# An attention and feed-forward layer on one core: q and k stored in HBM as they are stacked, and x brought in transposed

### What is the reference?

```python
def _L0_attn_ref(x, wq, wk, wv, wo):
    b, s, _ = x.shape
    q, k, v = (split into 16 heads of 16: x @ wq, x @ wk, x @ wv)
    q = _rope(q, THETA)
    k = _rope(k, THETA)
    scores = jnp.einsum('hbqd,hbkd->hbqk', q, k) * scale
    scores = jnp.where(causal, scores, -jnp.inf)
    attn = jax.nn.softmax(scores, axis=-1)
    o = jnp.einsum('hbqk,hbkd->hbqd', attn, v)
    return o.transpose(1, 2, 0, 3).reshape(b, s, D_V) @ wo

h = concatenate([x, -x]);  h = relu(s0 * h @ w(k0)) * 2
h = relu(s1 * h @ w(k1)) * 2;  h = s2 * h @ w(k2)        # w: +1 where k, else -1

x = _layernorm(x + attn(x));  x = _layernorm(x + ffn(x))
```

### What does the change do?

The stores of the q and k parts now write the scratch in the order of the stack (with repeated parts written as often as the stack needs them), six transfers for each 128 features in place of two; the columns of wq and wk are permuted on the host, and the tables with them, so that each row of a stack is one contiguous run for all four heads. A stack is then read with one transfer for q and one for k in place of six each. x is also handed in transposed (`xt`) and goes straight to `x_t`; the turning of x on TensorE, its copies on ScalarE and the copy of x to `x_res` on GpSimd are gone, and `x_res` is loaded directly. The units that held the turning of x take maxima like the others. The loads at the start are in a new order.

```diff
-Q_PARTS = (0, 1, 2, 0, 1, 0)
-K_PARTS = (0, 0, 0, 1, 1, 2)
-KR = HD * len(Q_PARTS)
+Q_RUNS = ((0, 3, 0), (3, 2, 0), (5, 1, 0))
+K_RUNS = ((0, 3, 0), (3, 2, 1), (5, 1, 2))
+KR = HD * 6
...
 MX_AT = (shares(TURN_AT[2] - TURN_LATER + 1 - MX_MLP, (0, 0, 3, 2, 3, 2, 2, 3, 3, 3, 3, 3))
-         + shares(MXB - 2 - TURN_AT[2] + TURN_LATER, (0, 2, 4, 0, 4, 4, 4, 4, 4, 0, 4, 4, 0)) + (0,) * (2 + NU))
+         + shares(MXB - 2 - TURN_AT[2] + TURN_LATER, (0, 2, 4, 4, 4, 4, 4, 4, 4, 0, 4, 4, 4)) + (0,) * (2 + NU))
 MX_AT_FIRST = (shares(TURN_AT[1] + 1 - MX_FIRST, (4, 4, 4, 4, 4, 4, 4))
-               + shares(MXB - 1 - TURN_AT[1] - 1, (4, 4) + (4, 4, 4, 0, 4, 4, 0, 4, 4) + (4, 4, 4, 0, 4, 4, 0))
+               + shares(MXB - 1 - TURN_AT[1] - 1, (4, 4) + (4, 4, 4, 0, 4, 4, 4, 4, 4) + (4, 4, 4, 0, 4, 4, 4))
                + (0,) * (2 + NU))
...
-            sp.dma_start(id_sb[:, :], ident).then_inc(id_in, 16)
-            sp.dma_start(x_in[:, :, :], x[0].rearrange("(t p) d -> p t d", p=P)).then_inc(x_loaded, 16)
+            sp.dma_start(x_t, xt[0].rearrange("(c p) n -> p c n", p=P)).then_inc(xt_loaded, 16)
...
             sp.dma_start(tri_sb[:, :], tri).then_inc(tables_in, 16)
+            sp.dma_start(id_sb[:, :], ident).then_inc(id_in, 16)
+            sp.dma_start(x_res[:, :, :], x[0].rearrange("(t p) d -> p t d", p=P)).then_inc(x_loaded, 16)
             sp.dma_start(w_o[:, :, :], wo.rearrange("(c p) n -> p c n", p=P)).then_inc(w_qkvo_in, 16)
...
-                sp.dma_start(scratch[n // 2, n % 2].rearrange("r p n -> p r n"), parts[:, n % 2, :, :])\
-                    .then_inc(stored[n % 2], 16)
+                for half in range(2):
+                    rows = parts[half * HG * HD:(half + 1) * HG * HD, n % 2, :, :]
+                    for r, m, part in (Q_RUNS, K_RUNS)[n % 2]:
+                        src = rows[:, part:part + m, :] if n % 2 == 0 else \
+                            rows[:, part, :].unsqueeze(1).to_broadcast([HG * HD, m, S])
+                        sp.dma_start(scratch[n // 2, n % 2, half, r:r + m].rearrange("r p n -> p r n"), src)\
+                            .then_inc(stored[n % 2], 16)
...
-                    for r in range(len(Q_PARTS)):
-                        src = scratch[c, qk, parts_of[r], row:row + HG * HD, :].rearrange("(j d) n -> d j n", d=HD)
-                        sp.dma_start(st[r * HD:(r + 1) * HD, buf, :, :], src).then_inc(stacked[buf], 16)
+                    sp.dma_start(st[0:KR, buf, :, :].rearrange("p j n -> p (j n)"),
+                                 scratch[c, qk, half].rearrange("r (d j) n -> (r d) (j n)", j=HG))\
+                        .then_inc(stacked[buf], 16)
...
-            def load_x(nxt):
-                sp.wait_ge(x_kept, nxt)
+            def load_x(b):
+
+                sp.wait_ge(res_done, b * T)
                 sp.sem_inc(sp_passed, 1)
-                sp.wait_ge(xt_mm, nxt * 2)
+                sp.dma_start(x_res[:, :, :], x[b].rearrange("(t p) d -> p t d", p=P)).then_inc(x_loaded, 16)
+
+            def load_xt(nxt, f):
+
+                sp.wait_ge(qk_mm, nxt * 4)
                 sp.sem_inc(sp_passed, 1)
-                sp.dma_start(x_in[:, :, :], x[nxt].rearrange("(t p) d -> p t d", p=P)).then_inc(x_loaded, 16)
+                if f is not None:
+                    sp.wait_ge(ff_mm, f * 40 + 40)
+                    sp.sem_inc(sp_passed, 1)
+                sp.dma_start(x_t, xt[nxt].rearrange("(c p) n -> p c n", p=P)).then_inc(xt_loaded, 16)
...
             def one(b, f, last=False):
                 stack(b, 0)
                 stack(b, 1)
+                if not first(b):
+                    load_x(b)
                 store_parts(b, 2)
                 store_parts(b, 3)
                 stack(b, 2)
-                if not last:
-                    load_x(b + 1)
                 max_rows(b, 0)
                 if f is not None:
                     store_out(f, 0)
                 max_rows(b, 1)
                 if f is not None:
                     store_out(f, 1)
+                if not last:
+                    load_xt(b + 1, f)
                 stack(b, 3)
...
-                        if ot or xt:
+                        if ot:
                             assert n == 0
...
-                            if ot:
-                                turn_o(b, g - 1)
-                            else:
-                                turn_x(b + 1, g - 1)
+                            turn_o(b, g - 1)
...
-                        if u == XT_UNIT and g in (1, 2) and not last:
-                            copy_xt(b + 1, g - 1)
...
-                pool.tensor_copy(x_res[:, :, :], x_in[:, :, :]).then_inc(x_kept, 1)
...
-            SWAP = [i ^ 1 for i in range(32)]
+            SWAP = [i ^ HG for i in range(32)]
...
-    row = np.arange(P) % HD
+    row = np.arange(P) // HG % HD
...
+    def feature_major(w):
+        w = np.asarray(w)
+        return np.ascontiguousarray(w.reshape(D, G, HG, HD).transpose(0, 1, 3, 2).reshape(D, D))
...
-        "wq": np.ascontiguousarray(L0_attn_wq),
-        "wk": np.ascontiguousarray(L0_attn_wk),
+        "wq": feature_major(L0_attn_wq),
+        "wk": feature_major(L0_attn_wk),
```

More of the change, by code:

```diff
@@ L40 @@
 SCALE = float(HD) ** -0.5
-Q_PARTS = (0, 1, 2, 0, 1, 0)
-K_PARTS = (0, 0, 0, 1, 1, 2)
-KR = HD * len(Q_PARTS)
+Q_RUNS = ((0, 3, 0), (3, 2, 0), (5, 1, 0))
+K_RUNS = ((0, 3, 0), (3, 2, 1), (5, 1, 2))
+KR = HD * 6
+STORED = 16 * 2 * len(Q_RUNS)
 KM = KR + 3
@@ L104 @@
 MX_FIRST = TURN_AT[0] + 6
-OT_UNIT, XT_UNIT = 3, 6
+OT_UNIT, SPLIT_UNIT = 3, 6
 def shares(total, weights):
@@ L144, in first, with build @@
     return isinstance(b, int) and b == 0
-def build(nc, x, wq, wk, wv, wo, k0, k1, k2, s0, s1, s2, cos, sin, ident, tri, out, scratch):
+def build(nc, x, wq, wk, wv, wo, k0, k1, k2, s0, s1, s2, cos, sin, ident, tri, xt, out, scratch):
     with ExitStack() as ctx:
@@ L177, in build @@
         w1_bias = sb("w1_bias", [P, 1], F32)
-        x_in = sb("x_in", [P, T, D], F32)
         x_res = sb("x_res", [P, T, D], F32)
@@ L227, in build @@
         x_loaded = sem("x_loaded")
-        x_kept = sem("x_kept")
-        xt_mm, xt_copied = sem("xt_mm"), sem("xt_copied")
+        xt_loaded = sem("xt_loaded")
         v_mm, v_copied = sem("v_mm"), sem("v_copied")
@@ L276, in stacked_value @@
         def stacked_value(b, g):
-            return b * 384 + 192 * (1 + (g == 3)) if STACK_OF[g] == 0 else b * 192 + 192
+            return b * 64 + 32 * (1 + (g == 3)) if STACK_OF[g] == 0 else b * 32 + 32
         block = ctx.enter_context(nc.Block())
@@ L305, in store_parts @@
                 sp.sem_inc(sp_passed, 1)
-                sp.dma_start(scratch[n // 2, n % 2].rearrange("r p n -> p r n"), parts[:, n % 2, :, :])\
-                    .then_inc(stored[n % 2], 16)
+                for half in range(2):
[5 more added lines that the diff above has]
+                            .then_inc(stored[n % 2], 16)
             def stack(b, g):
-                c, row, buf = g // 2, (g % 2) * HG * HD, STACK_OF[g]
+                c, half, buf = g // 2, g % 2, STACK_OF[g]
                 if g == 3:
@@ L318, in stack @@
                     sp.sem_inc(sp_passed, 1)
-                for qk, st, parts_of in ((0, q_st, Q_PARTS), (1, k_st, K_PARTS)):
-                    if row == 0:
-                        sp.wait_ge(stored[qk], b * 32 + 16 * c + 16)
+                for qk, st in ((0, q_st), (1, k_st)):
+                    if half == 0:
+                        sp.wait_ge(stored[qk], b * 2 * STORED + STORED * c + STORED)
                         sp.sem_inc(sp_passed, 1)
-                    for r in range(len(Q_PARTS)):
-                        src = scratch[c, qk, parts_of[r], row:row + HG * HD, :].rearrange("(j d) n -> d j n", d=HD)
-                        sp.dma_start(st[r * HD:(r + 1) * HD, buf, :, :], src).then_inc(stacked[buf], 16)
+                    sp.dma_start(st[0:KR, buf, :, :].rearrange("p j n -> p (j n)"),
+                                 scratch[c, qk, half].rearrange("r (d j) n -> (r d) (j n)", j=HG))\
+                        .then_inc(stacked[buf], 16)
             def max_rows(b, g):
@@ L383, in turn @@
                                  skip_group_check=True)
[L385 to L394, removed]
             def project_v(b, h):
@@ L399, in project_v @@
                     pe.wait_ge(v_copied, b * 2 + 1)
-                elif first(b):
-                    pe.wait_ge(xt_copied, 2)
-                else:
+                elif not first(b):
                     pe.wait_ge(exp_done, b * 72 - 1)
@@ L415, in project_qk @@
                     if n == 0:
-                        pe.wait_ge(xt_copied, b * 2 + 2)
+                        pe.wait_ge(xt_loaded, b * 16 + 16)
                         if not first(b):
@@ L601, in attention @@
                         ot = u == OT_UNIT and g > 0
-                        xt = u == XT_UNIT and g in (1, 2) and not last
                         if g == G - 1 and u == 0 and not last:
```

(31 more changed lines are left out.)

### Where does the old version spend its time?

One profiled execution on the slowest core, in us unless ns is written; L12 is line 12 of the kernel. 1 busy time (PEld: TensorE's weight loads), 2 busy tenths in 40 slices (PEclk: granted clock), 3 DMA queues, 4 the chain that ended last, 5 costly groups with the idle time before them and its releaser, 6 DMA issues.

```text
span 1973.9 us, 46284 instructions
## 1 busy us (share of the span) xinstructions
PE 1832.9 (93%) x19265; PEld 964.0 (49%) x19265; DVE 1411.2 (71%) x4350; ACT 848.6 (43%) x996; POOL 372.9 (19%) x366
## 2 busy tenths in 40 slices
PE   5699999899998999989999999989999899998898
PEld 3244555445554455545455454554555445554454
DVE  4786599665987569864898558976598766987334
ACT  1356422673226722366225643157422663236621
POOL 4211320221201311112211123012220231211100
PEclk9599999999999999999999999999999999999999
DMA  5620522205302043022332041320531204302000
GB/s 158 127 35 4 97 50 49 45 11 89 86 13 45 19 81 86 17 41 57 57 72 51 7 89 31 75 45 3 97 65 34 45 19 81 65 13 45 2 1 22
DMA packets 69856, 100.11 MB, mean 51 GB/s; under 512 B 13328, under 2 KB 32528, under 8 KB 69648
## 3 DMA queue, kind: packets, MB, share of 16 engines
q1 hardware_dynamic: 69648, 97.16, 24.7%
HBM read 62.79 MB, written 33.55 MB: 49 GB/s over the span
## 4 chain that ended last, share of the span: by engine, by line
PE 65%; DVE 15%; issue 6%; ACT 5%; DMA 4%; POOL 3%; SPq 2%; POOLq 0%; DVEq 0%; ACTq 0%
PE psum L505 18%; PE psum L475 18%; PE psum L577 8%; PE psum L464 6%; PE psum L491 5%; DVE mx L1030 5%; ACT region L767 4%; PE psum L429 4%; PE psum L382 3%; DMA k_st<-scratch 3%; PE psum L406 3%; SPq L325 2%; DVE mx L1026 2%; DVE dump L1034 2%; PE psum L681 2%
## 5 line engine op out<-in xcount | busy, mean ns | idle before, releaser
L767 ACT ACTIVATE region<-psum 128x1024 f32<-128x1024 f32 x576 | 557.0, 1027 | 315.3 <-PE psum L505 314.6
L1030 DVE TENSOR_REDUCE mx<-psum 128x1 f32<-128x512 f32 (+2 forms) x1120 | 571.6, 525 | 126.6 <-PE psum L505 120.3
L505 PE MATMUL psum<-k_st,q_st 96*32 96x512 bf16 (+7 forms) x3768 | 457.7, 335 | 73.8 <-DMA k_st<-scratch 44.3
L475 PE MATMUL psum<-region,w 128*128 128x512 f16 x2048 | 519.8, 378 | 0.0
L760 ACT ACTIVATE region<-psum 128x512 f16<-128x512 f32 x256 | 152.8, 597 | 557.0 <-PE psum L475 445.1
L505 PE MATMUL psum<-q_st,k_st 99*32 99x512 bf16 (+4 forms) x5976 | 333.3, 333 | 20.1 <-ACT region L767 11.5
L577 PE MATMUL psum<-region,v_all 128*32 128x256 f32 (+3 forms) x4096 | 325.3, 412 | 2.1 <-POOL region L872 2.1
L872 POOL TENSOR_SCALAR_AFFINE_SELECT region<-region 128x512 f32<-128x512 f32 x256 | 170.2, 684 | 801.8 <-ACT region L767 801.4
L505 PEld LDWEIGHTS psum<-k_st,q_st 96*32 96x32 bf16 (+1 forms) x3768 | 147.4, 96 | 320.8 <-DVE mx L1034 63.8
L475 PEld LDWEIGHTS psum<-region,w 128*128 128x128 f16 x2048 | 195.1, 97 | 213.3
L1034 DVE CUSTOM_DVE_ANT_0 dump<-psum,tri_sb 128x128 bf16<-128x128 f32 x896 | 235.2, 281 | 0.0
(11 more groups left out here) (80 smaller groups left out, 1322.7 us busy)
## 6 DMA issues: line engine op xcount, KB each, us to landing
scratch<-parts SPq DMA_DIRECT2D x32, 768.0 KB, 4.4
q_st<-scratch SPq DMA_DIRECT2D x192, 128.0 KB, 5.3
k_st<-scratch SPq DMA_DIRECT2D x192, 128.0 KB, 7.2
x_in<-in_x SPq DMA_DIRECT2D x8, 1024.0 KB, 9.7
out<-y SPq DMA_DIRECT2D x16, 512.0 KB, 3.0
q_st<-m_parts SPq DMA_DIRECT2D x96, 8.0 KB, 1.9
region<-in_k SPq DMA_DIRECT2D x1, 1024.0 KB, 9.6
cos_sb<-in_cos SPq DMA_DIRECT2D x1, 512.0 KB, 5.5
```

What stands on the lines that cost most here:

```text
L475: mm = pe.matmul(psum[:, q, :], w1[:, c, o * P:(o + 1) * P], a[:, c, :], start=(c == 0 and i == 0), stop=(c == 7 and i == 1), skip_group_c ...
L505: mm = pe.matmul(psum[i:i + columns[0], bank, col:col + n], weights[..., at + i:at + i + columns[0]], moving, start=start, stop=stop, skip ...
L767: act.activation(probs[:, U % RING, 2 * h:2 * h + 2, :], psum[:, 2 * h:2 * h + 2, :], ACT.Exp, scale=SCALE).then_inc(exp_done, 1)
L1030: op = dve.tensor_reduce(mx[:, g % 2, j, t, a // BANK:a // BANK + 1], psum[:, bank, col:col + wide], AX.X, ALU.max)
```

### What were the times without the change?

| | us |
|---|---|
| median of three runs | 1973.98 |
| lowest and highest | 1972.17, 1976.27 |
| profiled execution, its own time | 1975.93 |
| profiled execution, its span | 1973.9 |
| PE busy | 1832.9 (93%) |
| DVE busy | 1411.2 (71%) |
| ACT busy | 848.6 (43%) |
| POOL busy | 372.9 (19%) |
| waits of PE for `k_st<-scratch` | 44.3 in 8 places, longest 13.8 |
| DMA, mean rate over the span | 51 GB/s |

### What happened to the run time?

Faster: a run takes 3.1% less time than it did.

The changed kernel takes 1914.46 us (median of four runs, 1913.74 to 1915.48) against 1974.85 us for the kernel before on the same chip. The ratio is 0.969, with a 95% interval of 0.9675 to 0.9705. The forecast was 1952 us, so the gain is 60.4 us where 22 were forecast.

A forecast was written before the change was run, and what follows sets the result against it. TensorE was taken to bound the attention stage, though not alone: DVE's reading of the maxima and the wait for the last k stack also held it. Terms -14 - 16 - 10 + 14 + 4 = -22 us gave 1952 us, between 1934 and 1971.

The forecast's parts named there:

- Turning x no longer costs 2.04 us of TensorE a batch: Attention stage: the 16 transposes of x, two groups of 1.02 us a batch, leave the path in seven batches, -14 us.
- The maxima spread over two more units: Last head group: 37 steps over about ten units instead of eight; 2 of 13 us DVE pacing go, eight batches, -16 us.
- GpSimd's copy of x holds up DVE: Scaling of x1: four DVE operations take 2.92 us against 1.36 during the copy; 1.5 us saved seven times, -10 us.
- The transposed x, 1 MB, goes ahead of the stack of group 3: Queue after the output store: 3 MB instead of 2 MB; 2 us put on each of seven batches, +14 us.
- the 7 us: Group 3 stack: how much later it lands at the old queue rate with 3 MB to move instead of 2 MB.
- The start, +4 us: First projection, which waits for w_o until 13.56: 1 MB more goes ahead of it, about 4 us added.
- The forecast's way to a slower kernel: Larger rows bring no rate, group 3 stack 7 us later in seven batches, no pacing won: 2003 us; slower given 0.10.

### Why the forecast went the right way and missed the size

The forecast was a gain of 22 us: 40 us taken off the path, 18 us put on it. The measured gain is 60.4 us. **It has two parts: about 36 to 40 us of work and waiting left the path, close to the forecast, and about 25 us came from the stack of q and k for head group 3, which landed sooner where it was forecast to land later.**

- *Turning x no longer costs 2.04 us of TensorE a batch, 14 us in seven.* The two groups of 1.02 us are gone from the chain. This term was not run alone.
- *The maxima spread over two more units, 16 us.* Right: with those two units left without maxima again, and nothing else changed, the changed kernel took 1930.6 us in place of 1914.5, 16.2 us more.
- *GpSimd's copy of x holds up DVE, 10 us.* Right in mechanism: TensorE's wait for the scaled x1 went from 16.3 to 4.7 us without the copy. With the copy put back the kernel took 1928.9 us, 14 us more by the medians and 10.1 us by the profiled spans. But that run also loads the next x ahead of the maxima rows again, which costs 3.9 us in batch 0, so the copy's own price lies between 6 and 10 us.
- *The transposed x, 1 MB, goes ahead of the stack of group 3, which then lands 2 us later in seven batches: +14 us.* **This is the step that failed.** The stack took 11.3 us from issue to landing in place of 12.7 in batch 1; TensorE's waits for it fell from 30.5 to 14.0 us in batches 1 to 7, and its time at half clock around them (granted clock 0.50) from 30.7 to 13.7 us, which is worth up to 8.5 us. Together that is -25 us in place of +14 us, a difference of 39 us, and the whole miss is 37.5 us. With q and k stored as they are stacked and read with one transfer a side, and nothing else changed, the kernel took 1950.7 us, 26.7 us less than the 1977.4 us of before on that chip.
- *Why the term was mis-sized.* The forecast put down the better rate to 8 KB rows and fewer issues, and let it only give back most of the 7 us. Two runs showed that neither is the reason. With 8 KB rows but six transfers of 16 partitions a side, the kernel took 1960.2 us and the queue moved 160 GB/s. With 2 KB rows and four transfers a side over 96 partitions each, it took 1906.0 us, the queue moved 273 GB/s, and a 2 KB packet took 126 ns in place of 228. The rate goes with how many partitions one transfer writes; from the kernel before to the changed one it rose from 148 to 255 GB/s. The 1 MB itself does cost something: with its load behind the stack the changed kernel took 1905.3 us, 9.1 us less.
- *The half clock behind the stall was left out of the sum.* It stood in the profile before: 36 matmuls behind the landing took 2.33 us, against 1.27 us once the stall was shorter, at granted clocks of 0.50 and 1.00.
- *The start, +4 us.* The first projection began 2.0 us later, the first scores with maxima rows 1.2 us later. Two things that the forecast left out stand in this figure. The stores of q and k, six in place of one for each 128 features of either and twice the bytes, delay those scores: in the kernel that had them without the rest of the change they began 4.8 us later than before. And the next x no longer goes ahead of the maxima rows: with that load back in its old place they began 3.9 us later than in the changed kernel.
- *The forecast's way to a slower kernel: the stack lands 7 us later, 2003 us.* Without the new scratch this mechanism is real: with x transposed but the twelve reads kept, stalls rose to 4.6 to 8.3 us a batch. But they came to 43.0 us in seven batches against 30.5 before, 1.8 us more a batch and not 7, and with what had left the path that kernel took 1952.0 us.

The changed kernel also stands still on TensorE twice without waiting for any semaphore, 3.6 us together; the kernel before never does. 36 to 40 and 25, less 1 us at the start and these 3.6, add to 56 to 60, against 60.4 measured.

### What carries over to other kernels?

Look at how many partitions one transfer writes before its row size or the number of transfers: the same 1.5 MB moved at 148 and 160 GB/s in pieces of 16 partitions and at 255 and 273 GB/s in pieces of 96. When a load goes into a queue ahead of one that TensorE waits for, take the queue's rate from the busy stretches of the profile and ask whether the change alters it, and price a stall of TensorE with the clock behind it. A small operation on an engine off the path can still hold the path when it shuts DVE out at the wrong moment: look for one operation in a group whose maximum is several times its median.

### What did the hardware show that was not expected?

- The granted clock fell to half at or behind stalls of TensorE of 3.9 to 4.7 us in each of batches 1 to 7 of the kernel before. In the changed kernel it fell after stalls of 2.1, 3.2 and 3.7 us and not after 0.9, 1.6 and 2.5 us, so the length of the stall alone does not decide it.
- TensorE can stand still with no semaphore to wait for while large transfers fill the DMA engines. The kernel before has no such gap; the changed one has 2.0 us at 137 us and 1.5 us at 825 us. The longest, 3.7 us, stands in batch 0 of the kernel with the transposed x and the twelve slow reads, so it is not tied to a quick stack. In each of these gaps of 0.6 us and more, in all the runs, TensorE went on 1.2 to 1.9 us after a 16 KB packet of the instruction queue had ended. That it had run out of instructions is read from this coincidence; no run tested it.
- 96 and 128 partitions are not alike: the load of the transposed x, 128 partitions with 4 KB rows, had packets of 159 ns (412 GB/s over 16 engines, by the median packet), the stack, 96 partitions, packets of 506 ns with 8 KB rows and of 126 ns with 2 KB rows (259 and 260 GB/s). What makes the difference was not followed.
